# Moments of the last stage's second chunk by two accumulating passes of ScalarE, its norm applied by VectorE

### What is the reference?

```python
def _layernorm(x, axis=-1, eps=1e-05):
    m = jnp.mean(x, axis=axis, keepdims=True)
    v = jnp.var(x, axis=axis, keepdims=True)
    return (x - m) / jnp.sqrt(v + eps)
...
    x = _layernorm(x + _L0_attn_ref(x, ...), axis=-1)
    x = _layernorm(x + _L0_ffn_ref(x, L0_ffn_W_gate, L0_ffn_W_up, L0_ffn_W_down), axis=-1)
    return x
```

### What does the change do?

Chunk 1's mean and sum of squared deviations come from two passes of ScalarE that write to a scratch tile and accumulate. The first gives minus the mean, the second squares the chunk with that as its bias. They stand ahead of ScalarE's two remaining norm passes (chunks 0 and 2). GpSimd divides the sum by 512, adds epsilon and takes the power. VectorE drops the moments of chunk 1, and applies its norm ahead of that of chunk 3. The queue that stores the chunks waits for VectorE's two passes for the last two stores.

```diff
@@ -125,6 +125,8 @@
         mv = sb("mv", [P, CPH, 2])
         rstd = sb("rstd", [P, CPH])
         shift = sb("shift", [P, CPH])
+
+        last_m, last_v = sb("last_m", [P, 1]), sb("last_v", [P, 1])
 
 
         with ExitStack() as former:
@@ -272,6 +274,7 @@
         acc_ps, acc_free, bn_rdy, mv_rdy, ve_rdy, rstd_rdy, ln_rdy, lt_ps, lt_hi, lt_lo = map(
             sem, ("acc_ps", "acc_free", "bn_rdy", "mv_rdy", "ve_rdy", "rstd_rdy", "ln_rdy", "lt_ps", "lt_hi", "lt_lo"))
         last_copied, last_joined = sem("last_copied"), sem("last_joined")
+        last_mean, last_squares, last_floor = sem("last_mean"), sem("last_squares"), sem("last_floor")
         minus_mean, shift_rdy, act_ln_rdy = sem("minus_mean"), sem("shift_rdy"), sem("act_ln_rdy")
         out_done = sem("out_done")
 
@@ -382,10 +385,10 @@
 
             for half in range(NHALF):
                 for t in range(CPH):
-                    if half == 0 or t < CPH - 1:
+                    if half == 0 or t < 2:
                         sp.wait_ge(act_ln_rdy, (NHALF + half) * CPH + t + 1)
                     else:
-                        sp.wait_ge(ln_rdy, 1)
+                        sp.wait_ge(ln_rdy, t - 1)
                     n = half * CPH + order(NHALF + half)[t]
                     sp.dma_start(out[n], resid[:, n, :]).then_inc(out_done, 16)
             sp.wait_ge(out_done, 16 * NCH)
@@ -476,10 +479,16 @@
                 n = s * CPH + i
                 if s == len(STAGES) - 1:
 
-                    pool.wait_ge(ve_rdy, n + 1)
+                    if t == 1:
+                        pool.wait_ge(last_squares, 1)
+                        pool.tensor_scalar(rstd[:, t:t + 1], last_v[:, :], 1.0 / DM, EPS, ALU.mult, ALU.add)\
+                            .then_inc(last_floor, 1)
+                        pool.wait_ge(last_floor, 1)
+                    else:
+                        pool.wait_ge(ve_rdy, n + 1 if i < 2 else n)
                     pool.tensor_tensor(rstd[:, t:t + 1], rstd[:, t:t + 1], half_neg[:, :], ALU.pow)\
                         .then_inc(rstd_rdy, 1)
-                    if i < CPH - 1:
+                    if i < 2:
                         pool.wait_ge(rstd_rdy, n + 1)
                         pool.tensor_scalar(shift[:, t:t + 1], mv[:, t, 0:1], rstd[:, t:t + 1], -1.0,
                                            ALU.mult, ALU.mult).then_inc(shift_rdy, 1)
@@ -1337,7 +1346,15 @@
             act.wait_ge(h2_rdy, NCH)
             act.activation(hid[:, :], B_ACC[1][:, :], ACT.Copy).then_inc(last_copied, 1)
 
-            for t in range(CPH - 1):
+
+            act.wait_ge(last_joined, 1)
+            act.wait_ge(hsq, NCH)
+            act.activation(junk[:, :], resid[:, (NHALF - 1) * CPH + 1, :], ACT.Copy, scale=-1.0 / DM,
+                           accum_out=last_m[:, :]).then_inc(last_mean, 1)
+            act.wait_ge(last_mean, 1)
+            act.activation(junk[:, :], resid[:, (NHALF - 1) * CPH + 1, :], ACT.Square, bias=last_m[:, :],
+                           accum_out=last_v[:, :]).then_inc(last_squares, 1)
+            for t in range(2):
                 ln_apply(len(STAGES) - 1, t)
 
 
@@ -1714,10 +1731,11 @@
             def moments(s, i):
 
                 t, count = order(s)[i], s * CPH + i + 1
+                if s == len(STAGES) - 1 and i == CPH - 1:
+
+                    count -= 1
                 if s < len(STAGES) - 1:
                     dve.wait_ge(acc_free, s * CPH + max(order(s)[:i + 1]) + 1)
-                elif t == 1:
-                    dve.wait_ge(last_joined, 1)
                 else:
                     dve.wait_ge(acc_free, s * CPH + (1, 0, 2, 3)[t])
                 dve.bn_stats(bn[:, t, :], resid[:, STAGES[s][2] * CPH + t, :]).then_inc(bn_rdy, 1)
@@ -1733,6 +1751,13 @@
                 dve.wait_ge(rstd_rdy, s * CPH + t + 1)
                 dve.tensor_scalar(resid[:, n, :], resid[:, n, :], mv[:, t, 0:1], rstd[:, t:t + 1],
                                   ALU.subtract, ALU.mult).then_inc(ln_rdy, 1)
+
+            def ln_second(s):
+                n = STAGES[s][2] * CPH + 1
+                dve.wait_ge(rstd_rdy, s * CPH + 3)
+                dve.wait_ge(last_mean, 1)
+                dve.tensor_scalar(resid[:, n, :], resid[:, n, :], last_m[:, :], rstd[:, 1:2],
+                                  ALU.add, ALU.mult).then_inc(ln_rdy, 1)
 
             def ln_lo(half, i):
                 tok = slice(LN_ORDER[i] * P, (LN_ORDER[i] + 1) * P)
@@ -1823,9 +1848,9 @@
             moments(s, 0)
             join(s, 2)
             moments(s, 1)
-            moments(s, 2)
             join(s, CPH - 1)
             moments(s, CPH - 1)
+            ln_second(s)
             ln_last(s, CPH - 1)
```

### Where does the old version spend its time?

One profiled execution on the slowest core, in us unless ns is written; L12 is line 12 of the kernel. 1 busy time (PEld: TensorE's weight loads), 2 busy tenths in 40 slices (PEclk: granted clock), 3 DMA queues, 4 the chain that ended last, 5 costly groups with the idle time before them and its releaser, 6 DMA issues.

```text
span 533.9 us, 8791 instructions
## 1 busy us (share of the span) xinstructions
PE 520.8 (98%) x3259; PEld 457.9 (86%) x3259; DVE 444.8 (83%) x659; ACT 331.3 (62%) x516; POOL 87.3 (16%) x136
## 2 busy tenths in 40 slices
PE   7999999999999999999999999999999999999995
PEld 5886678777789999999999999999999989989983
DVE  4896899996677989878997898798978998988765
ACT  6688748862755745655577666556576666575642
POOL 5403404663300000000060000000600000140003
PEclk9999999999999999999999999999999999999999
DMA  8565523311303333322233332223333124222602
GB/s 268 170 201 180 190 89 110 101 39 35 123 1 119 119 119 119 116 82 77 84 118 119 120 111 87 75 86 119 119 118 116 68 77 157 103 71 104 217 2 79
DMA packets 15370, 58.81 MB, mean 110 GB/s; under 512 B 1984, under 2 KB 2016, under 8 KB 12256
## 3 DMA queue, kind: packets, MB, share of 16 engines
q1 hardware_dynamic: 14256, 56.40, 30.7%
q10 hardware_dynamic: 1072, 1.85, 1.1%
HBM read 53.51 MB, written 4.73 MB: 109 GB/s over the span
## 4 chain that ended last, share of the span: by engine, by line
PE 86%; DVE 7%; issue 3%; ACT 2%; DMA 1%; SPq 0%; POOL 0%; ACTq 0%; POOLq 0%; DVEq 0%
PE bank L544 27%; PE bank L546 26%; PE bank L545 26%; DVE xbc L1389 3%; PE bank L551 1%; PE bank L643 1%; PE bank L668 1%; DMA resid<-in_x 1%; PE bank L664 1%; PE bank L672 1%; DVE pair_lo L1354 1%; DVE act_lo L1378 1%; PE bank L638 0%; DVE wo_lo L1362 0%; PE bank L563 0%
## 5 line engine op out<-in xcount | busy, mean ns | idle before, releaser
L544 PE MATMUL bank<-t_hi,pair_hi 128*128 128x256 f32 x276 | 78.2, 283 | 0.8 <-issue 0.4
L545 PE MATMUL bank<-t_lo,pair_hi 128*128 128x256 f32 x276 | 77.3, 280 | 0.0
L546 PE MATMUL bank<-t_hi,pair_lo 128*128 128x256 f32 x276 | 77.2, 280 | 0.0
L544 PE MATMUL bank<-down_hi,g_hl 128*128 128x512 f32 x196 | 76.8, 392 | 0.1
L545 PE MATMUL bank<-down_lo,g_hl 128*128 128x512 f32 x196 | 76.4, 390 | 0.0
L546 PE MATMUL bank<-down_hi,g_hl 128*128 128x512 f32 x196 | 76.4, 390 | 0.0
L544 PE MATMUL bank<-act_hi,pair_hi 128*128 128x512 f32 (+1 forms) x204 | 72.3, 355 | 0.6 <-ACT sg L1187 0.5
L546 PE MATMUL bank<-act_hi,pair_lo 128*128 128x512 f32 (+1 forms) x204 | 69.8, 342 | 0.0
L545 PE MATMUL bank<-act_lo,pair_hi 128*128 128x512 f32 (+1 forms) x204 | 69.6, 341 | 0.0
L1086 ACT ACTIVATE down_hi<-down_raw 128x1024 fp32r<-128x1024 f32 (+1 forms) x23 | 24.0, 1041 | 70.0 <-PE bank L546 70.0
L1588 DVE TENSOR_TENSOR pair_lo<-pair_raw,pair_hi 128x1024 fp32r<-128x1024 f32 x48 | 58.5, 1219 | 0.0
(11 more groups left out here) (198 smaller groups left out, 1314.6 us busy)
## 6 DMA issues: line engine op xcount, KB each, us to landing
raw<-in_units SPq DMA_DIRECT2D x24, 1024.0 KB, 4.8
down_raw<-in_downs SPq DMA_DIRECT2D x22, 512.0 KB, 3.3
pair_raw<-in_pairs SPq DMA_DIRECT2D x14, 512.0 KB, 4.4
pair_rests<-pair_lo SPq DMA_DIRECT2D x5, 512.0 KB, 4.9
pair_lo<-pair_rests SPq DMA_DIRECT2D x5, 512.0 KB, 3.4
resid<-in_x SPq DMA_DIRECT2D x8, 256.0 KB, 6.5
down_raw<-in_firsts_w SPq DMA_DIRECT2D x8, 256.0 KB, 4.6
out<-resid SPq DMA_DIRECT2D x8, 256.0 KB, 2.9
```

The costliest lines, as they stand in the source:

```text
L544: pe.matmul(dst, w_hi, m_hi, start=start, stop=False, skip_group_check=shared)
L545: pe.matmul(dst, w_hi, m_lo, start=False, stop=False, skip_group_check=shared)
L546: return pe.matmul(dst, w_lo, m_hi, start=False, stop=stop, skip_group_check=shared)
```

### What were the times without the change?

| | |
|---|---|
| time, median of 3 runs | 535.06 us (534.83 to 536.13) |
| the profiled execution's own time | 535.59 us |
| its span | 533.9 us |
| PE busy | 520.8 us (98%) |
| VectorE (DVE) busy | 444.8 us (83%) |
| ScalarE (ACT) busy | 331.3 us (62%) |
| GpSimd (POOL) busy | 87.3 us (16%) |
| chain that ended last | PE 86%, DVE 7%, issue 3%, ACT 2%, DMA 1% |

### What happened to the run time?

About level: a run takes 0.37% more time than it did.

The kernel became slower: 537.06 us (median of 7 runs, 536.80 to 537.35) against 535.0 us before (median of 7). The ratio is 1.0037, with a 95% interval of 1.0028 to 1.0047, so about 2.0 us are lost. That is small, but well beyond the scatter, and outside the predicted range of 533.9 to 535.6 us.

The account below looks back on a forecast made before the run. The prediction took the tail after the last matmul to decide, ordered by VectorE and then by the four stores: 0.9 us gained, about 0.35 us left, so 0.4 us off 535.06 us gives 534.7 us; range 533.9 to 535.6 us.

Parts of the forecast that it names:

- The step that failed: Whole kernel: the change acts only in the last seven microseconds, after the last matmul, where VectorE sets the order.
- The sum: Tail after the last matmul: 0.9 us gained, about 0.35 us left after the stores; 0.4 us taken off 535.06 us.
- no term of the sum: Tail: every term stays well below 0.3% (1.6 us), so no measurable change is by far likeliest, chance 0.90.
- The way to the slower side: Tail: ScalarE passes of 0.8 us with hand-overs and store bursts of 1 us; last store 0.5 us later, 535.6 us; slower 0.04.
- VectorE's 0.9 us: Tail: without chunk 1's moments the last join starts some 0.9 us earlier; last chunk ready near 530.5 us.
- ScalarE's price: Tail: two added passes run from 526.55 to 528.05 us; first apply at about 528.1 us, first store 0.7 to 0.9 us later.
- The stores: End of the tail: four bursts of 0.75 us queue without gaps from 529.75 to 532.75 us, leaving about 0.35 us of gain.

Follow-up runs that it names:

- `t` alone: Kernel before the change with t1_hi, t1_lo and the tiles behind them up to down_lo 64 bytes further on: 537.47 us against 535.1 us, ratio 1.0045.
- `raw` alone: Kernel before the change with raw_hi, raw_lo, raw and g0_hl 64 bytes nearer the start, t1 and all behind unmoved: 536.6 us against 535.1 us, ratio 1.0025.

### Why was the prediction wrong?

**The main cause.** The change made the kernel 2.0 us slower because it declares two new tiles ahead of some of the matmuls' operands. They moved these operands by 64 bytes, and at the new addresses two kinds of 256-column matmul (`t` with `pair` and `act` with `raw`; `act` and `t` hold activations and sums of them, `raw` and `pair` weights and sums of them), the most frequent ones in the two stages of the second half of the tokens, took 283 ns each where they had taken 278 ns. With nothing but two unused tiles added to the kernel before, the time was 537.5 us against 535.2 us; with the change made without new tiles it was 534.5 us against 535.2 us; and with the new tiles kept but a spacer 64 bytes shorter, so that `raw`, `t` and all tiles behind them lay where they had been, 534.0 us. The kernel's chain of work runs through TensorE for 86% of the span, and between 252 and 340 us TensorE was busy for 88.00 of the 88 us, so nothing hides a slower matmul.

**The step that failed** is the first: "The change acts in the last seven microseconds, after the last matmul." The sum took everything ahead of the tail as unchanged, since no operation there was. In the traces the time from the joins at the end of the first of the four stages to the first join of the last grew from 273.11 to 275.72 us, so the stretch that the sum put at no change cost 2.6 us. The later sentence, that no term of the sum is near 0.3% (1.6 us), gave 0.90 to an unchanged time; the missing term is larger than that. The diff showed the declaration, and the kernel's declarations show tiles named `gap` and `space` that nothing reads, a sign that its layout matters. The way to the slower side that the prediction named, 0.8 us for each ScalarE pass and 1 us for each burst of a store, did not occur: the second pass started 0.76 us after the first, and four bursts took 2.9 us.

**VectorE's 0.9 us: right.** Without the third group of moments VectorE was to start the last join 0.9 us earlier; it started 1.0 us earlier against the first one. The last norm pass was to end near 530.5 us and ended at 530.55 us. This and the times below are those of the trace after less the 1.98 us by which its first join is late.

**ScalarE's price: right.** The two passes were to end near 528.05 us and the first apply to start at about 528.1 us. It started at 528.02 us. The pass with a bias took 0.72 us, the one without 0.63 us. The first store was issued 0.58 us later than before (528.84 against 528.26 us), slightly less than the 0.7 to 0.9 us given.

**The stores: right in kind.** They were to queue without gaps and to end near 532.75 us. In the DMA view of after they run at 325 to 448 GB/s without a pause from about 531.6 to 534.5 us, that is to 532.5 us. The last norm pass is ready 0.85 us earlier, but the bunched stores and the later first store leave 0.6 us of it: the part after the first join shrank from 10.0 to 9.5 us. Predicted was a gain of 0.4 us; measured without the new tiles was 0.7 us by the medians (534.47 against 535.16 us; ratio 0.9988, 0.9979 to 0.9997). The Trainium skill (DMA: Bandwidth & Descriptors, Where 436 GB/s comes from) gives 435 GB/s as the ceiling of the ports through which DMA reaches SBUF, and has the HBM side, at about 358 GB/s, bind for transfers between HBM and SBUF, as these stores are. The trace does not agree with the second figure: the 20 full slices of the bunched stores average 379 GB/s. That is below 435 GB/s, with one slice at 448 GB/s.

**What stays open.** The runs show which addresses cost, and a shift by 128 bytes, which cost nothing, speaks for the place modulo 128 bytes; they don't show what in the chip waits. In the second half's stages the traces fit one description. Mean ns of a product between 300 and 340 us, and in brackets the places of its two operands modulo 128 bytes:

| product | before | `t` and `raw` moved | `t` alone | `raw` alone |
|---|---|---|---|---|
| t_hi, pair_hi | 278 (64, 0) | 283 (0, 0) | 283 (0, 0) | 278 (64, 0) |
| act_hi, raw_hi | 278 (0, 64) | 283 (0, 0) | 278 (0, 64) | 282 (0, 0) |
| t_hi, raw_hi | 282 (64, 64) | 283 (0, 0) | 278 (0, 64) | 279 (64, 0) |
| act_hi, pair_lo | 283 (0, 0) | 282 (0, 0) | 283 (0, 0) | 282 (0, 0) |

In this table the products whose operands start at the same place modulo 128 bytes took 282 or 283 ns, those whose operands start 64 bytes apart 278 or 279 ns. No run was made to test this description, and it does not reach further than these products. In the third stage, which works on the first half, `act_hi` with `raw_hi` did go from 280 to 282 ns, but `t_lo` with `pair_hi`, whose operands came to the same place as well, went from 282 to 278 ns; that stage grew by 0.15 us only.

For the 512-column products, of `down` with `g`, it is the other way round: they took 389 to 391 ns in the second stage before and after, with both operands at the same place, and up to 398 ns where only `raw` and `g0_hl` or only `t` and `down` were moved and the two could lie 64 bytes apart. This explains why the costs of the parts do not add: in the traces `t1` and the tiles behind it alone cost 1.98 us, `raw` and `g0_hl` alone 1.11 us and all of them 2.61 us, 0.48 us less than the sum, and the 512-column products took 0.60 and 0.79 us more in the two partial runs and 0.03 us more when all were moved.

### What carries over to other kernels?

A new tile, however small, moves every tile declared behind it. In a kernel whose chain is TensorE, put new small tiles in columns of old ones or behind all operands of matmuls, and compare the start addresses of those operands modulo 128 bytes, and of the two operands of one product with each other, before crediting or blaming the operations that were changed. When a difference is found, first align landmarks that both traces have; and when a trace shows the loss where no operation changed, add the declarations alone to the old kernel, which isolates the layout in one run.

### What did the runs show of the hardware?

- TensorE's rate of 256-column products (of operands split into a high and a low fp32 part) depended on where the operands start: with the start of one operand moved by 64 bytes, so that both lay at 0 modulo 128 bytes, the mean went from 278 to 283 ns (for `act_lo` with `raw_hi` 120 ns from start to start instead of 113 to 119, mixed). 128 bytes more gave back the old time, 534.96 us against 535.1 us. With two unused tiles as the only difference the loss was 2.3 us out of 535, 0.4% of the kernel, and the granted clock of the stretch was 1.00 in both.
- The Trainium skill (SBUF — State Buffer, Who interferes with whom) says that only the port pair shared by VectorE and GpSimd causes contention, and that TensorE's reads of weights and of the moving operand have a port each. The measurement limits how far that can be leaned on: TensorE's rate did depend on the addresses of these two operands, with GpSimd busy for 8.03 of the 88 us in both layouts. Whether what it met is contention or the fetch of the operands themselves no run here shows.
- Four stores of 256 KB, issued within 2.1 us by one queue, ran back to back at about 370 GB/s (1.05 MB in 2.9 us); issued over 3.5 us, in the kernel before, they had left gaps of 0.1 to 0.3 us.
